# A last expert in plain fp32 by tile, two sums on GpSimd, and gate rows in three transfers, in an attention, expert and retrieval kernel on eight cores

## The chip, the cores and the metric

The kernel runs on all eight cores of one Trainium2 chip, each with one sequence of 256 tokens of 128 features; nothing is exchanged between the cores. Each core has TensorE (PE in the profile, its weight loads PEld), VectorE (DVE), ScalarE (ACT), GpSimd (POOL) and SyncE (SP), each with its own program; they meet through semaphores. The metric is the device time of the slowest core in microseconds: 77.57, the median of three runs (77.51 to 77.61).

## The reference

A feed-forward part with attention and eight gated experts, a retrieval part, and the same feed-forward part again:

```python
x = x + 0.5 * ffn(layernorm(x))
x = x + retrieval(layernorm(x))
x = x + 0.5 * ffn(layernorm(x))

def ffn(x):                       # 256 x 128 per core
    q, k, v = x @ Wq + bq, x @ Wk + bk, x @ Wv + bv
    x = x + softmax(q @ k.T / sqrt(128)) @ v @ Wo + bo
    gates = softmax(x @ Wg + bg)                  # 8 experts
    hmid = relu(x @ W1[e] + b1[e])                # 128 -> 512, each expert
    return x + sum_e gates[:, e] * (hmid @ W2[e] + b2[e])

def retrieval(x):                 # decayed, strictly later positions
    w = decay ** max(s - t - 1, 0) * (s > t)
    return ((x * q_scale) @ (x * k_scale).T * w) @ x * out_scale
```

All data is fp32.

## The kernel before

The columns of a sequence are kept as two tiles of 128 tokens; tile 1 comes first everywhere (`ORDER`). The kernel runs in two stages (`PHASES`, `k` 0 and 1), one for each feed-forward part, with the retrieval between them. A stage is an attention (`attention`), and then the experts as 16 pairs: expert `e` has the pairs 2e and 2e+1, each of 256 of its 512 hidden features. For each pair TensorE does the `up` matmuls (W1), ScalarE adds the bias and takes the ReLU (`relu`), and TensorE does the `down` matmuls (W2), four pairs behind (`LAG`). Two pairs of an expert make up its sum over 512 features in a bank of PSUM. VectorE then multiplies that by the gate (`gate`) and adds it to `facc` (`add`).

A matmul of fp32 operands goes through TensorE in several passes. So most matmuls are done in a split form: an operand is rounded to fp32r (`hi`), what is left is a second fp32r number (`lo`), and three matmuls (`wlo*hhi`, `whi*hhi`, `whi*hlo`) take the place of one. The splits have to be made: `whi` by casts on ScalarE (`cast_w_hi`) or by a transfer that converts, `wlo` by a subtraction on GpSimd (`split_w_lo`, 128 x 512 each), `hhi` by ScalarE or VectorE (`hi`), `hlo` by VectorE (`lo`). `MODE` says for each pair whether its `down` is split (IN_BANK, IN_SBUF) or plain fp32 (WHOLE). In stage one the pairs 0 to 3 and 15 are WHOLE before.

Each engine's program is written out by hand. On VectorE a round of the expert loop is `lo` of a pair and then, by the table `GATE_AT`, the gate and the addition of an expert. On ScalarE it is `relu`, `hi`, and by the table `CASTS_AT` casts of weights for later experts. The gates' softmax (`gate_shift`, `gate_exp`, `gate_norm`) stands near the start of a stage; the gates are then transposed, written to DRAM and read back with each expert's row spread over all partitions (`gbc`, the gate rows).

After the last expert of stage one TensorE folds (`fold`): it transposes the sum back to rows and centres it, each for the sum without the last expert (`facc`) and for the last expert (`end_gated`). VectorE takes mean and variance of the rows (`stats`, `mv`), and the retrieval follows as one chain over TensorE, ScalarE and VectorE. Stage two's attention scales, transposes and goes on in the same way; `ub` there is the residual column with a bias, 128 x 256 in SBUF, on VectorE.

Names that recur: `wvo` is Wv times Wo, made in the attention of stage one; `nmx` the negative row maximum of the scores; `ex` their exponential; `zF` the attention's result, the experts' input; `gts` the normalised gates; `squares` the squares that give the norm of stage two.

## Time and profile before

| | |
|---|---|
| median of three runs | 77.57 us |
| the profiled execution | 77.69 us |
| its span, from the first to the last instruction | 75.9 us |
| spans of the eight cores | 75.3 to 75.9 us |
| granted TensorE clock, all cores | 1.000 |
| VectorE busy | 53.6 us (71%) |
| ScalarE busy | 52.9 us (70%) |
| GpSimd busy | 27.0 us (36%) |

The profile is of one execution, on its slowest core; 1.79 us of that execution lie outside the span. Times in a row count from the start of the span. Matmuls are pipelined: the start of one to the start of the next is what it costs, while the duration beside it holds its latency. A fp32 matmul has two records.

### The profile page before, as it was taken

To read this page: it belongs to the slowest core of one execution; us is meant where nothing else is said; L and a number is where in the kernel's file an instruction comes from. 1 tells how busy PE (TensorE), PEld (TensorE's weight loads), DVE (VectorE), ACT (ScalarE), POOL (GpSimd) and SP (SyncE) were. 2 spreads that over 40 slices of the span, in tenths; PEclk is the share of its full clock that TensorE was granted. 3 is DMA by queue.
4 is the path that set the end of the run, shared out by engine and by line. 5 is a ranking of instruction groups with operands and counts; after the bars stand their busy time and mean duration, and the time that the engine had idled before them with its cause. 6 is when DMAs were issued, how large, how long until landed. Compare 5 with 4: busy or idle time off the path is not lost.

```text
span 75.9 us, 1586 instructions; the slowest of 8 cores (75.3 to 75.9 us)
## 1 busy us (share of the span) xinstructions
PE 71.7 (94%) x531; PEld 66.0 (87%) x531; DVE 53.6 (71%) x144; ACT 52.9 (70%) x139; POOL 27.0 (36%) x39
## 2 busy tenths in 40 slices
PE   5999999999999999998999999899999999999960
PEld 2388988879999999996988997799999999999950
DVE  1257578590099598999778677777757689999960
ACT  0562653999999999999244638149999999995000
POOL 6223000299999998299354560000000000000000
DMA  0999899996019917920000000000004810000002
GB/s 3 166 198 205 274 328 358 309 334 272 4 50 186 359 66 211 272 78 0 0 0 0 0 0 0 0 9 0 0 4 164 337 52 9 0 0 4 0 0 69
DMA packets 3207, 8.20 MB, mean 108 GB/s; under 512 B 496, under 2 KB 1408, under 8 KB 3200
## 3 DMA queue, kind: packets, MB, share of 16 engines
q1 hardware_dynamic: 2480, 6.90, 30.4%
q0 software_dynamic: 288, 1.05, 5.0%
q10 hardware_dynamic: 432, 0.16, 0.8%
q8 instruction: 4, 0.07, 0.3%
q14 instruction: 3, 0.02, 0.1%
HBM read 7.96 MB, written 0.15 MB: 107 GB/s over the span
## 4 chain that ended last, share of the span: by engine, by line
PE 84%; DVE 8%; issue 4%; ACT 1%; DVEq 0%; ACTq 0%
PE up_ps L415 8%; PE up_ps L416 7%; PE up_ps L421 7%; PE down_ps L469 7%; PE up_ps L402 7%; PE down_ps L466 6%; PE down_ps L465 6%; PE down_ps L453 6%; PE up_ps L531 4%; PE up_ps L309 3%; PE down_ps L339 3%; DVE down_ps L847 2%; PE up_ps L374 2%; DVE hlo L817 2%; PE down_ps L359 2%
## 5 line engine op out<-in xcount | busy, mean ns | idle before, releaser
L993 POOL TENSOR_TENSOR wlo<-wraw,whi 128x512 fp32r<-128x512 f32 (+1 forms) x16 | 19.6, 1257 | 9.5 <-ACT whi L569 7.8
L630 ACT ACTIVATE hF<-up_ps,pcol 128x256 f32<-128x256 f32 x42 | 17.3, 474 | 3.0 <-PE up_ps L402 2.5
L415 PE MATMUL up_ps<-zhi,wlo 128*128 128x256 f32 x54 | 15.9, 294 | 0.0
L416 PE MATMUL up_ps<-zhi,whi 128*128 128x256 f32 x54 | 15.0, 278 | 0.0
L421 PE MATMUL up_ps<-zlo,whi 128*128 128x256 f32 x54 | 14.9, 277 | 0.0
L469 PE MATMUL down_ps<-hlo,whi 128*128 128x256 f32 x50 | 14.4, 288 | 0.3 <-DVE hlo L817 0.2
L465 PE MATMUL down_ps<-hhi,wlo 128*128 128x256 f32 x50 | 14.0, 281 | 0.0
L466 PE MATMUL down_ps<-hhi,whi 128*128 128x256 f32 x50 | 14.0, 280 | 0.0
L817 DVE TENSOR_TENSOR hlo<-hF,hhi 128x512 fp32r<-128x512 f32 x14 | 9.7, 689 | 2.9 <-ACT hhi L637 1.6
L415 PEld LDWEIGHTS up_ps<-zhi,wlo 128*128 128x128 f32 x54 | 10.2, 188 | 0.2
L416 PEld LDWEIGHTS up_ps<-zhi,whi 128*128 128x128 f32 x54 | 10.1, 188 | 0.1
L421 PEld LDWEIGHTS up_ps<-zlo,whi 128*128 128x128 f32 x54 | 10.1, 188 | 0.0
L469 PEld LDWEIGHTS down_ps<-hlo,whi 128*128 128x128 f32 x50 | 9.4, 188 | 0.8 <-DVE hlo L817 0.8
L466 PEld LDWEIGHTS down_ps<-hhi,whi 128*128 128x128 f32 x50 | 9.4, 188 | 0.0
L465 PEld LDWEIGHTS down_ps<-hhi,wlo 128*128 128x128 f32 x50 | 9.4, 188 | 0.0
L630 ACT ACTIVATE up_ps<-up_ps,pcol 128x256 f32<-128x256 f32 x22 | 8.8, 439 | 0.0
L817 DVE TENSOR_TENSOR hlo<-up_ps,hhi 128x512 fp32r<-128x512 f32 x11 | 7.6, 689 | 1.3 <-ACT hhi L637 0.9
L569 ACT CAST whi<-wraw 128x512 fp32r<-128x512 f32 (+1 forms) x12 | 7.0, 603 | 0.0
L847 DVE SCALAR_TENSOR_TENSOR down_ps<-down_ps,pcol,gbc 128x256 f32<-128x256 f32 x14 | 6.8, 485 | 0.0
L637 ACT CAST hhi<-hF 128x512 fp32r<-128x512 f32 x10 | 6.2, 619 | 0.3
L402 PE MATMUL up_ps<-zF,wraw 128*128 128x128 f32 (+1 forms) x28 | 5.3, 335 | 0.3 <-DVE zF L787 0.3
L453 PE MATMUL down_ps<-hF,wraw 128*128 128x256 f32 x20 | 5.1, 378 | 0.0
(166 smaller groups left out, 127.6 us busy)
## 6 DMA issues: line engine op xcount, KB each, us to landing
wraw<-experts SPq DMA_DIRECT2D x8, 512.0 KB, 10.1
gbc<-gate_rows SPq DMA_DIRECT2D x4, 512.0 KB, 5.4
whi<-experts POOLq DMA_DIRECT2D x2, 512.0 KB, 5.5
shp<-decay_shapes SPq DMA_DIRECT2D x1, 192.0 KB, 6.2
wattn<-attn_weights SPq DMA_DIRECT2D x1, 132.0 KB, 3.9
wattn<-attn_weights SPq DMA_DIRECT2D x1, 128.0 KB, 3.7
xs<-x_rows SPq DMA_DIRECT2D x1, 64.0 KB, 2.4
xs<-x_rows ACTq DMA_DIRECT2D x1, 64.0 KB, 2.6
```

Of the source, the lines that this page charges most:

```text
L402: last = pe.matmul(dst, wraw[:, e, 0, tile(d)], zF[:, tokens], start=True, stop=True)
L415: pe.matmul(dst, w1lo[:, e, tile(d)], zhi[:, :], start=True, stop=False)
L416: pe.matmul(dst, w1hi[:, e, tile(d)], zhi[:, :], start=False, stop=False)
L421: last = pe.matmul(pair_bank(k, p)[:, i * SEQ:(i + 1) * SEQ], w1hi[:, e, tile(d)], zlo[:, :], start=False, stop=True)
L453: last = pe.matmul(dst, wraw[:, e, 1, tile(d)], kept(k, p)[:, i * SEQ:(i + 1) * SEQ], start=(d == 0), stop=(d == DQ - 1))
L465: pe.matmul(dst, w2lo[:, e, tile(d)], hhi[:, slot(k, p), cols], start=(d == 0), stop=False)
L466: pe.matmul(dst, w2hi[:, e, tile(d)], hhi[:, slot(k, p), cols], start=False, stop=False)
L469: last = pe.matmul(dst, w2hi[:, e, tile(d)], hlo[:, slot(k, p), cols], start=False, stop=(d == DQ - 1))
L630: act.activation(h, up, ACT.Relu, bias=pcol[:, COL_B1 + n:COL_B1 + n + 1]).then_inc(relu_done, 1)
L817: dve.tensor_tensor(hlo[:, slot(k, p), :], h, hhi[:, slot(k, p), :].bitcast(F32), ALU.subtract).then_inc(lo_done, 1)
L847: dve.scalar_tensor_tensor(out=gated[e % 4], in0=down_ps[e % 4][:, 0:SEQ], scalar=pcol[:, COL_B2 + e:COL_B2 + e + 1], in1=gbc[:, e, :], op ...
L993: pool.tensor_tensor(wlo[:, e, n, cols], wraw[:, e, n, cols], whi[:, e, n, cols].bitcast(F32), ALU.subtract).then_inc((w1lo_done, w2lo_don ...
```

## The change

1. The gate rows are fetched in three transfers (experts 0 and 1, 2 and 3, 4 to 7) instead of two halves.
2. Pair 14 of stage one becomes WHOLE as pair 15 is: no `hi` on ScalarE, no `lo` on VectorE, no `whi` and `wlo` of expert 7's W2. The last expert's `down` is done by tile (`end_downs`): first all four blocks of 128 features for tile 1, then for tile 0, each into a bank of its own, and VectorE gates each tile when it is done (`finish`).
3. The gates' products of experts 4 and 5 of stage one go to SBUF (`late_gated`) and GpSimd adds them to `facc`.
4. The fold goes tile by tile, with all four matmuls of a tile together.
5. In the attention of stage one `wvo` is computed ahead of the scores.
6. The cast of expert 2's W1 stands behind the gates' exponential on ScalarE, not ahead of it.
7. GpSimd: the memsets at the start move to VectorE, the two converting transfers become one, the mask of the decay is one instruction instead of two, the row scale is made by tile. The splits of experts 0 and 1 move behind the work for the retrieval: one before the rows of stage two's input are made, three behind.

```diff
-GATE_HALVES = 2
+GATE_PARTS = ((0, 2), (2, 4), (4, 8))
+LAST_PART = 4
...
-MODE = ((WHOLE,) * WHOLE_UP + (IN_BANK,) * (NPAIR - 1 - WHOLE_UP) + (WHOLE,),
+MODE = ((WHOLE,) * WHOLE_UP + (IN_BANK,) * (NPAIR - PPE - WHOLE_UP) + (WHOLE,) * PPE,
...
-CAST_AHEAD_OF_GATES = (2, 0)
-CASTS_AT = {0: ((2, 1),), 1: ((3, 0),), ...
-            5: ((6, 0),), 6: ((6, 1),), 9: ((7, 0),), 10: ((7, 1),)}
+ON_POOL = (4, 5)
+CASTS_AT = {0: ((2, 0), (2, 1)), 1: ((3, 0),), ...
+            5: ((6, 0),), 6: ((6, 1),), 9: ((7, 0),)}
...
 # SyncE
-                for i in range(GATE_HALVES):
-                    es = slice(i * NE // GATE_HALVES, (i + 1) * NE // GATE_HALVES)
-                    sp.dma_start(gbc[:, es, :], gate_rows[k, es, :].partition_broadcast(P)).then_inc(gbc_in[i], 16)
+                for i, (first, end) in enumerate(GATE_PARTS):
+                    sp.dma_start(gbc[:, first:end, :], gate_rows[k, first:end, :].partition_broadcast(P)).then_inc(gbc_in[i], 16)
...
 # TensorE
+                if k == 0:
+                    pe.wait_ge(wattn_in, 16)
+                    pe.matmul(up_ps[1][:, 0:P], wvT, wo, start=True, stop=True).then_inc(wvo_ready, 1)
                 for n, i in enumerate(ORDER):
...
+            def end_downs():
+                e = NE - 1
+                pe.wait_ge(sum_done, e - 3)
+                for t in (1, 0):
+                    for d in range(DQ):
+                        p = NPAIR - PPE + d // PAIR
+                        if t == 1 and d % PAIR == 0:
+                            pe.wait_ge(relu_done, PAIR * (p + 1))
+                        cols = slice((d % PAIR) * SEQ + t * P, (d % PAIR) * SEQ + (t + 1) * P)
+                        last = pe.matmul(end_down_ps[t], wraw[:, e, 1, tile(d)], kept(0, p)[:, cols], start=(d == 0), stop=(d == DQ - 1))
+                    last.then_inc(down_ready, 1)
...
                     pe.matmul(fold_ps[t], facc[:, tile(t)], half_ident[:, :], start=True, stop=False)
-                pe.matmul(center_ps[1], metric[:, :], facc[:, tile(1)], start=True, stop=False)
-
-                for n, t in enumerate(ORDER):
                     pe.wait_ge(end_gate_done, n + 1)
                     pe.matmul(fold_ps[t], end_gated[:, tile(t)], half_ident[:, :], start=False, stop=True).then_inc(fold_ready, 1)
-                    if t == 0:
-                        pe.matmul(center_ps[0], metric[:, :], facc[:, tile(0)], start=True, stop=False)
+                    pe.matmul(center_ps[t], metric[:, :], facc[:, tile(t)], start=True, stop=False)
...
 # VectorE
+                dst = late_gated[:, ON_POOL.index(e), :] if k == 0 and e in ON_POOL else gated[e % 4]
...
-                            if e < NE - 3:
+                            if e < NE - 3 and not (k == 0 and e in ON_POOL):
                                 add(k, e)
...
 # GpSimd
-            for e in DMA_CASTS:
-                cast_w_hi(e)
-            for e in range(CASTS_AHEAD_OF, NE):
-                split_w_lo(e)
-            split_w_lo(0)
-            split_w_lo_part(1, 0)
+            pool.dma_start(whi[:, first, :, :], experts[:, first, :, :]).then_inc(whi_in, 16)
+            split_w_lo_part(NE - 1, 0)
+            for i, e in enumerate(ON_POOL):
+                pool.wait_ge(sum_done, e)
+                pool.wait_ge(gate_done, e + 1)
+                pool.tensor_tensor(facc[:, :], late_gated[:, i, :], facc[:, :], ALU.add).then_inc(sum_done, 1)
...
+            for n, t in enumerate(ORDER):
+                pool.wait_ge(var_done, TL + n + 1)
+                pool.tensor_scalar(var_eps[:, t:t + 1], mv[:, 1, t, 1:2], EPS, None, ALU.add).then_inc(eps_done, 1)
+                pool.wait_ge(eps_done, n + 1)
+                pool.tensor_tensor(rstd[:, 1, t:t + 1], var_eps[:, t:t + 1], mhalf[:, t:t + 1], ALU.pow).then_inc(row_scale_done, 1)
+            split_w_lo_part(0, 0)
             pool.wait_ge(xcT_ready, TL)
             for t in ORDER:
                 pool.wait_ge(sq_done[t], 1)
                 pool.tensor_scalar(xs[:, t, :], xs[:, t, :], mv[:, 1, t, 0:1], None, ALU.add).then_inc(rows_done, 1)
-            split_w_lo_part(1, 1)
+            split_w_lo_part(0, 1)
+            split_w_lo(1)
```

How the instructions stand. First TensorE, at the end of stage one: the `down` of the last pairs and the first matmuls of the fold, before.

```order
L465 MATMUL down_ps<-hhi,wlo 128x256
L466 MATMUL down_ps<-hhi,whi 128x256
L469 MATMUL down_ps<-hlo,whi 128x256
L453 MATMUL down_ps<-hF,wraw 128x256 x2
L488 MATMUL down_ps<-half_ident,facc 128x128 x2
L489 MATMUL up_ps<-facc,metric 128x128
L493 MATMUL down_ps<-half_ident,end_gated 128x128
L496 MATMUL up_ps<-end_gated,metric 128x128
```

The first three are the end of pair 14, the fourth is pair 15. The same place now:

```order
L472 MATMUL down_ps<-hlo,whi 128x256
L485 MATMUL down_ps<-hF,wraw 128x128 x4
L485 MATMUL up_ps<-hF,wraw 128x128 x4
L504 MATMUL down_ps<-half_ident,facc 128x128
L506 MATMUL down_ps<-half_ident,end_gated 128x128
L507 MATMUL up_ps<-facc,metric 128x128
L508 MATMUL up_ps<-end_gated,metric 128x128
```

The row ahead of the new matmuls is the last of pair 13; both pairs of expert 7 are now the eight fp32 matmuls of one tile each.

VectorE, in the last rounds of stage one before: `hlo` of the pairs 12, 13 and 14 with the gates of the experts 4, 5 and 6 (the numbers behind names are banks).

```order
L817 TENSOR_TENSOR hlo<-up_ps0,hhi 128x512
L847 SCALAR_TENSOR_TENSOR down_ps0<-down_ps0,pcol,gbc 128x256
L862 TENSOR_TENSOR facc<-down_ps0,facc 128x256
L817 TENSOR_TENSOR hlo<-up_ps1,hhi 128x512
L847 SCALAR_TENSOR_TENSOR down_ps1<-down_ps1,pcol,gbc 128x256
L817 TENSOR_TENSOR hlo<-up_ps2,hhi 128x512
L862 TENSOR_TENSOR facc<-down_ps1,facc 128x256
L847 SCALAR_TENSOR_TENSOR down_ps2<-down_ps2,pcol,gbc 128x256
```

And now:

```order
L827 TENSOR_TENSOR hlo<-up_ps0,hhi 128x512
L859 SCALAR_TENSOR_TENSOR late_gated<-down_ps0,pcol,gbc 128x256
L827 TENSOR_TENSOR hlo<-up_ps1,hhi 128x512
L859 SCALAR_TENSOR_TENSOR late_gated<-down_ps1,pcol,gbc 128x256
L859 SCALAR_TENSOR_TENSOR down_ps2<-down_ps2,pcol,gbc 128x256
```

Two additions and the `hlo` of pair 14 have left VectorE; the additions stand on GpSimd now.

ScalarE at the start of the experts of stage one, before: the ReLU of pair 0, a cast of weights, the gates' exponential, the second cast.

```order
L630 ACTIVATE hF<-up_ps,pcol 128x256 x2
L569 CAST whi<-wraw 128x512
L641 ACTIVATE lex<-lsh 128x16
L569 CAST whi<-wraw 128x512
L630 ACTIVATE hF<-up_ps,pcol 128x256 x2
```

And now:

```order
L642 ACTIVATE hF<-up_ps,pcol 128x256 x2
L653 ACTIVATE lex<-lsh 128x16
L581 CAST whi<-wraw 128x512 x2
L642 ACTIVATE hF<-up_ps,pcol 128x256 x2
```

The exponential has passed the first cast.

## Rows read from the trace of the kernel before

**Rows 1.** The page's busy times: engine, busy us, share, instructions.

```profile
PE 71.7 (94%) x531; PEld 66.0 (87%) x531; DVE 53.6 (71%) x144; ACT 52.9 (70%) x139; POOL 27.0 (36%) x39
```

**Rows 2.** The chain that ended last: start us, us, what.

```profile
35.38 0.70 DVE hlo L817
...
71.24 0.89 PE down_ps L506 x8
```

**Rows 3.** TensorE's timeline, end of stage one: start us, us, instruction, [idle before].

```profile
33.71 0.28 PE L465 MATMUL down_ps<-hhi,wlo 128*128 128x256 f32 x1
...
34.40 0.28 PE L465 MATMUL down_ps<-hhi,wlo 128*128 128x256 f32 x1
...
35.04 0.39 PE L469 MATMUL down_ps<-hlo,whi 128*128 128x256 f32 x1 [0.24 <-DVE hlo L817]
...
36.12 0.39 PE L469 MATMUL down_ps<-hlo,whi 128*128 128x256 f32 x1
...
36.70 1.02 PE L453 MATMUL down_ps<-hF,wraw 128*128 128x256 f32 x4
37.56 0.61 PE L488 MATMUL down_ps<-half_ident,facc 128*128 128x128 f32 x4
...
39.39 0.40 PE L521 MATMUL up_ps<-rqT,total 128*128 128x128 f32 x2
```

**Rows 4.** VectorE's timeline, last rounds of stage one.

```profile
33.96 0.43 DVE L862 TENSOR_TENSOR facc<-down_ps,facc 128x256 f32<-128x256 f32 x1
34.30 0.68 DVE L817 TENSOR_TENSOR hlo<-up_ps,hhi 128x512 fp32r<-128x512 f32 x1
...
35.38 0.69 DVE L817 TENSOR_TENSOR hlo<-up_ps,hhi 128x512 fp32r<-128x512 f32 x1
```

**Rows 5.** ScalarE's timeline, second half of stage one.

```profile
29.54 0.41 ACT L569 CAST whi<-wraw 128x256 fp32r<-128x256 f32 x1
...
33.35 0.59 ACT L637 CAST hhi<-up_ps 128x512 fp32r<-128x512 f32 x1
```

**Rows 6.** GpSimd's timeline, stage one.

```profile
14.67 12.49 POOL L993 TENSOR_TENSOR wlo<-wraw,whi 128x512 fp32r<-128x512 f32 x10 [7.52 <-ACT whi L569]
...
30.02 0.74 POOL L993 TENSOR_TENSOR wlo<-wraw,whi 128x256 fp32r<-128x256 f32 x1 [0.29 <-ACT whi L569]
```

**Rows 7.** Timelines of TensorE, VectorE and ScalarE, attention of stage one.

```profile
8.04 0.39 PE L343 MATMUL up_ps<-wattn 128*128 128x128 f32 x2
...
8.91 0.42 DVE L761 TENSOR_REDUCE nmx<-down_ps 128x1 f32<-128x256 f32 x1 [0.24 <-PE down_ps L339]
...
9.37 0.47 ACT L607 ACTIVATE ex<-down_ps,nmx 128x256 f32<-128x256 f32 x1
```

**Rows 8.** Timelines of VectorE, ScalarE and TensorE, gates of stage one.

```profile
13.94 0.17 DVE L827 TENSOR_TENSOR lsh<-lg,nlmx 128x16 f32<-128x16 f32 x1
...
13.91 0.62 ACT L569 CAST whi<-wraw 128x512 fp32r<-128x512 f32 x1
14.41 0.22 ACT L641 ACTIVATE lex<-lsh 128x16 f32<-128x16 f32 x1
...
16.24 0.36 PE L415 MATMUL up_ps<-zhi,wlo 128*128 128x256 f32 x1
```

**Rows 9.** The line of `gts`, both stages: duration ns min/median/max, first and last start.

```profile
L838 DVE TENSOR_TENSOR gts<-lex,lrc x2: 169/532/895, 15.1 to 52.7; 128x16 f32<-128x16 f32 x2
```

**Rows 10.** Timelines of GpSimd and VectorE, retrieval and attention of stage two.

```profile
40.08 0.73 POOL L1037 TENSOR_TENSOR rstd<-var_eps,mhalf 128x2 f32<-128x2 f32 x1
...
43.70 1.27 POOL L993 TENSOR_TENSOR wlo<-wraw,whi 128x512 fp32r<-128x512 f32 x1
...
42.07 0.29 DVE L934 SCALAR_TENSOR_TENSOR squares<-xs 128x128 f32<-128x128 f32 x1
...
44.72 0.41 DVE L755 TENSOR_SCALAR ub<-uT,bvo 128x256 f32<-128x256 f32 x1
...
45.38 0.88 DVE L761 TENSOR_REDUCE nmx<-down_ps 128x1 f32<-128x256 f32 x2 [0.26 <-PE down_ps L339]
```

80 lines of the change are left out of this document (37 added, 43 removed).

## The prediction

> **What bounds the kernel now.** I read the page's busy times first, then the chain of waits, then the timelines of the stretches that the diff touches. TensorE is busy 94% of the span [rows 1], so an edit pays only if it removes matmul time or a hole in TensorE's row. Most of the span is a stream without holes. The reader is to see one place where it is not: towards the end of stage one the chain leaves TensorE and runs through VectorE's `hlo` [rows 2]. In the timeline of TensorE one pair of the split form takes 0.69 us (33.71 to 34.40), but the two pairs from 34.40 on take until 36.70, 2.30 us instead of 1.38 [rows 3]. The missing 0.92 us are two waits for `hlo`, of pairs 13 and 14: TensorE's third matmul starts at 35.04 and at 36.12, just when the `hlo` that VectorE began at 34.30 and 35.38 are done [rows 3, 4]. VectorE is late there since each of its rounds holds `hlo`, a gate and an addition, back to back.
>
> **The change, part by part.**
>
> *Last expert of stage one in plain fp32.* Pair 14 loses its `hi` on ScalarE, its `hlo` on VectorE and six matmuls. Before, the last two pairs are 0.69 of split matmuls and 0.86 of fp32 ones (36.70 to 37.56), 1.55 us. Now they are eight fp32 matmuls of 128 columns. Four of these take 0.89 us at the end of the kernel [rows 2], so eight take 1.78: +0.23 us on TensorE. In exchange the wait of pair 14 has no cause left. The activations that they read come from ScalarE, which loses a `hi` (0.59 us as the one at 33.35, [rows 5]) ahead of the last one, so they are ready.
>
> *Sums of experts 4 and 5 on GpSimd.* VectorE loses the addition at 33.96, which spaced its `hlo` of pair 13 by 0.34 us (33.96 to 34.30) [rows 4]. ScalarE loses the half cast at 29.54 (0.41 us, of which 0.1 overlaps its neighbours), ahead of the `hi` of pair 13, which ends at 33.94 [rows 5]. With the addition alone gone, `hlo` of pair 13 starts at 33.96 and ends at 34.65; with ScalarE's gain and the earlier start of the stage (below) it starts near 33.6 and ends near 34.3. TensorE wants it at 34.63 (34.40 plus two steps of 0.115). So between 0.05 and nothing is left of this wait, and I take the whole 0.92 us as gone. GpSimd's own price: a 256-column two-input operation takes 0.74 us there [rows 6]. Expert 5's gate ends 1.08 us after the start of `hlo` 13 (34.30 to 35.38 in rows 4, one `hlo` and one gate), at about 34.7; plus 0.1 to hand over and 0.74, the sum is there at 35.55. The next reader, the addition of expert 6, stands behind a gate that waits for pair 13's matmuls (end near 35.06, plus 0.2, plus 0.48: 35.75). Hidden by 0.2 us; if GpSimd were 0.4 slower, 0.2 would show on VectorE, and TensorE would still not see it, as it has the eight matmuls until 36.8.
> The Trainium skill (GPSIMD Engine Reference, section 4.1, Engine selection) speaks against this move: elementwise additions belong on VectorE, GpSimd being some two times slower with two inputs. By VectorE's 0.43 for the same shape [rows 4] that gives an estimate of 0.86 us, 0.1 more than the row; the sum would not change, because the addition has left the path.
>
> *Fold by tiles.* Before, TensorE goes from 37.56 to 39.39 with eight fp32 matmuls of 0.22 [rows 3]: 1.83 for 1.78 of work. Now tile 1 was gated while tile 0 was multiplied, so the 0.05 goes. Everything that starts the retrieval (variances, `rqT`) hangs on its end.
>
> *Attention of stage one: `wvo` ahead of the scores.* TensorE now does `wvo` (0.22 us, at 8.04 before [rows 7]) while it waits for `qT`, so the second pair of scores comes 0.22 earlier. VectorE waited 0.24 for them (maximum at 8.91), and ScalarE's exponential at 9.37 follows it. That one cannot start before the first exponential and its sum step are through, 0.20 earlier. From there on transposes, copies and `zn` follow one another; I take -0.18 us. Ends: 0 (the other tile decides) and -0.22.
>
> *Cast of expert 2 behind the gate's exponential.* The exponential can start when `lsh` is done (13.94 + 0.17, [rows 8]), at 14.15; the cast follows in 0.12 steps as before, 14.27 to 14.89, 0.36 later than now. GpSimd's first split, at 14.67 before [rows 6], starts at 15.03 and takes 1.27 (it steps by 1.25): done at 16.31 against 15.94. TensorE's first split matmul, at 16.24 [rows 8], now waits for it until about 16.39: +0.15 us, on the path, since the stream behind it is full until 34.4. Ends: 0 and +0.36. All later splits come with over 0.5 us in hand.
> The gain of this edit lies on VectorE. `gts` takes 0.17 us in stage two and 0.90 in stage one [rows 9], where it started at 15.1 and ended, at 16.0, as GpSimd's operation did. Now it comes 0.26 earlier, ahead of GpSimd. TensorE asks for it only right ahead of the matmul at 16.24, behind a row of fp32 ones, so the path gains nothing.
>
> *At no cost.* The three transfers of the gate rows: the same bytes, one more issue on SyncE; VectorE waits for none before, and the third is first read four gates after the first. The memsets on VectorE lie in its wait for the input, and the identity is not asked for until the warming matmuls are over. GpSimd's one larger weight transfer is read only after stage one. The `row_scale` by tile makes two pows of one of 0.73 us, which ended at 40.81 [rows 10]; the first is over before the second variance comes, so the end is near 39.9 now (40.81 less 0.77, and 0.15 for the smaller pow), and its reader stands just ahead of `squares`.
>
> *Splits of experts 0 and 1 behind stage one.* One now stands between the row scale and the rows, three behind. The last ends near 46.7 (43.70 less 0.77, plus three steps of 1.25), 5 us ahead of stage two's `gts` (52.7, [rows 9]), around which they are first read. But two operations of VectorE now have GpSimd beside them. `squares` (42.07 before, 41.30 now) falls where the first split ends, at 39.9 and 1.27, 41.17; it loses up to 0.2 if that is late. `ub` at 44.72 had GpSimd's 43.70 to 44.97 beside it before too, and took 0.41 [rows 10]; now further splits follow that one. Taken at 0, ends 0 and +1.0 (rival below).
> The rule behind this stands in the Trainium skill (SBUF — State Buffer, SBUF: two separate sides): an operation of VectorE with two SBUF inputs or in a two-port mode, and one of GpSimd, lock the same port pair, the first holding it to its end. By that rule the trace agrees: `gts` waited 0.73 us (0.90 less 0.17).
>
> **Sum.** -0.18 + 0.15 - 0.92 + 0.23 - 0.05 = -0.77 us. The profiled span is 75.9 and its execution took 77.69, so 1.79 lie outside and stay; that execution is 0.12 above the median 77.57, from which I count: 76.8 us.
>
> **Rivals.**
> *`ub` misses its turn (slower).* If at the end of a split GpSimd's next one takes the ports before VectorE's waiting `ub`, this waits another 1.25 us. Behind it stand the maxima at 45.38, with 0.26 of idle ahead [rows 10], and the whole softmax: +0.99, so 77.8. It decides as soon as the next split is queued at 44.97 (less the shift), which is now the case. For it: the queue without a gap. Against it: in stage one `gts` waited with nine splits queued and got its turn after the first [rows 6, 9]. 6%.
> *Only half of the hole closes.* `hi` or `hlo` of pair 13 is as late as before, because ScalarE, not VectorE, sets the pace (its `hi` at 33.35 came a step before `hlo`). Then 0.45 stays: 77.25. Against it: the half cast lies ahead. 14%.
> *The front gives nothing.* No gain in attention and the full 0.36 for the cast: 0.39 worse, 77.2. For it: the cast's path has no slack, and tile 1's chain did not get earlier. 14%.
> *More than forecast.* The cast costs nothing and attention brings 0.22: 76.6. 16%.
> The forecast itself, 76.65 to 77.0, has 50%.
>
> **How the numbers follow.** The range 76.4 to 77.4 takes in all but the slow rival and a tail below. About 0.2% (0.16 us) is what a measurement can tell from no change. Faster: the forecast, the gain above it and nearly all of the two half cases, 0.84. Within 0.2%: 0.08, from two rivals together or half of the `ub` wait. Slower: 0.08.
>
> **What would show it.** TensorE's row from the last split pair to the first retrieval matmul has no wait for `hlo`, and the way from the start of pair 13 to the end of the fold shrinks from 4.99 to 4.25 us. `zF` of stage one comes 0.18 earlier, the first split matmul only 0.03. `gts` takes 0.17. `ub` takes 0.41 and the maxima of stage two follow at once. Wrong it would be if `ub` took over 1 us, if TensorE still waited over 0.2 for `hlo`, or if GpSimd's sums were waited for.

## The result, and the profile after

The changed kernel takes 77.36 us, the kernel before in the same comparison 77.59 us (medians of 19 runs each). The ratio is 0.9974, with a 95% interval of 0.9963 to 0.9985: faster by 0.26%, or 0.2 us, where 0.77 us was forecast. The time lies inside the forecast's range, but the gain is under a third of what was said. Two slow executions of the changed kernel (79.14 and 86.31 us) are left out of the ratio, and four kernels below (one copy more; before with two casts fewer; memsets back and two copies; the first run of the cast first with two copies) met only slow ones, with the granted clock of one or both dies lowered, so that from these four only the time outside the spans is used, which for the kernel before stood there at 1.74 us, as elsewhere.

An execution's time is the span of its slowest core and something outside it. That something was taken as a constant of 1.79 us. It isn't one:

| | time | slowest span | outside the span |
|---|---|---|---|
| before | 77.59 | 75.9 | 1.74 (1.69 to 1.78) |
| after | 77.36 | 75.3 | 2.05 (1.97 to 2.11) |
| difference | -0.23 | -0.6 | +0.30 |

All are medians. The span and the time outside of before are those of 19 other executions of it, whose median time was 77.66, so the last two columns of its row do not add up to 77.59.

So the cores got through 0.6 us earlier, and 0.30 us of it was given back where no row of the trace stands.

The page of after, where [rows 1] stood before:

```profile
span 75.4 us, 1596 instructions; the slowest of 8 cores (74.5 to 75.4 us)
...
PE 71.4 (95%) x537; PEld 65.9 (87%) x537; DVE 51.9 (69%) x145; ACT 52.0 (69%) x137; POOL 27.4 (36%) x36
...
PE 93%; DVE 2%; issue 1%; ACT 0%; DVEq 0%
```

The last line is the chain by engine. `hlo`, the piece on VectorE in [rows 2], is not among its pieces any more. VectorE and ScalarE are less busy by 1.7 and 0.9 us, TensorE only by 0.3. And ScalarE has 137 instructions in place of 139: that number will matter.

TensorE's timeline at the end of stage one, to be read against [rows 3]:

```profile
34.66 0.28 PE L468 MATMUL down_ps<-hhi,wlo 128*128 128x256 f32 x1
...
35.36 1.05 PE L485 MATMUL down_ps<-hF,wraw 128*128 128x128 f32 x8
36.25 1.06 PE L485 MATMUL up_ps<-hF,wraw 128*128 128x128 f32 x8
37.14 0.39 PE L504 MATMUL down_ps<-half_ident,facc 128*128 128x128 f32 x2
...
38.93 0.39 PE L533 MATMUL up_ps<-rqT,total 128*128 128x128 f32 x2
```

Pair 13 now takes 0.70 us (34.66 to 35.36) without a wait, the two groups of eight fp32 matmuls 0.89 each, the fold 1.79. From the start of pair 13 to the first retrieval matmul it is 4.27 us, where 4.99 stood before and 4.25 was forecast.

The timelines of VectorE and ScalarE there, for [rows 4] and [rows 5]:

```profile
33.96 0.69 DVE L827 TENSOR_TENSOR hlo<-up_ps,hhi 128x512 fp32r<-128x512 f32 x1
34.57 0.48 DVE L859 SCALAR_TENSOR_TENSOR late_gated<-down_ps,pcol,gbc 128x256 f32<-128x256 f32 x1
...
37.34 0.35 DVE L894 SCALAR_TENSOR_TENSOR end_gated<-up_ps,pcol,gbc 128x128 f32<-128x128 f32 x1 [0.51 <-PE up_ps L485]
...
33.27 0.59 ACT L649 CAST hhi<-up_ps 128x512 fp32r<-128x512 f32 x1
33.75 1.58 ACT L642 ACTIVATE hF<-up_ps,pcol 128x256 f32<-128x256 f32 x4
```

`hlo` ends at 34.65, and TensorE wants it at 34.89: it is there. VectorE now waits for TensorE (0.51 us), not the other way round. ScalarE goes from the `hi` of pair 13 straight into its last four activations.

GpSimd's timeline, and VectorE's in stage two, for [rows 6] and [rows 10]:

```profile
34.10 0.73 POOL L1033 TENSOR_TENSOR facc<-late_gated,facc 128x256 f32<-128x256 f32 x1 [4.20 <-DVE late_gated L859]
35.19 0.73 POOL L1033 TENSOR_TENSOR facc<-late_gated,facc 128x256 f32<-128x256 f32 x1 [0.35 <-DVE late_gated L859]
...
40.20 1.28 POOL L1004 TENSOR_TENSOR wlo<-wraw,whi 128x512 fp32r<-128x512 f32 x1
...
43.27 3.77 POOL L1004 TENSOR_TENSOR wlo<-wraw,whi 128x512 fp32r<-128x512 f32 x3
...
41.61 0.29 DVE L945 SCALAR_TENSOR_TENSOR squares<-xs 128x128 f32<-128x128 f32 x1
...
44.20 0.49 DVE L765 TENSOR_SCALAR ub<-uT,bvo 128x256 f32<-128x256 f32 x1
44.86 0.88 DVE L771 TENSOR_REDUCE nmx<-down_ps 128x1 f32<-128x256 f32 x2 [0.17 <-PE down_ps L345]
```

The sums take 0.73 each and nobody waits for them. `ub` takes 0.49 us with three splits queued beside it, and VectorE is idle for 0.17 before the maxima: the slow rival, in which `ub` loses a whole split, did not happen.

The front, for [rows 7] and [rows 8] (ScalarE, GpSimd, VectorE and TensorE):

```profile
14.08 0.22 ACT L653 ACTIVATE lex<-lsh 128x16 f32<-128x16 f32 x1
14.20 1.12 ACT L581 CAST whi<-wraw 128x512 fp32r<-128x512 f32 x2
...
14.95 12.48 POOL L1004 TENSOR_TENSOR wlo<-wraw,whi 128x512 fp32r<-128x512 f32 x10 [7.58 <-ACT whi L581]
...
14.73 0.17 DVE L848 TENSOR_TENSOR gts<-lex,lrc 128x16 f32<-128x16 f32 x1
...
15.16 1.07 DVE L813 TENSOR_TENSOR dcy<-dcy 128x1 f32<-128x1 f32 x1
...
16.47 0.37 PE L418 MATMUL up_ps<-zhi,wlo 128*128 128x256 f32 x1
```

`gts` comes ahead of GpSimd's first split and takes 0.17 us instead of 0.90 [rows 9]; the small `dcy` behind it takes 1.07 in its place, and nobody waits for that. But the split starts at 14.95 instead of 14.67, ends near 16.22, and TensorE's first split matmul follows at 16.47.

**The span cut into pieces.** One profiled core can't tell 0.1 us, as the fronts of the cores differ by up to 1.0 us. But behind the front the pieces up to stage two's split matmuls are the same on all eight cores of before, and of after, to within 0.07 us, and the last one to 0.15. This table is worked out from TensorE's rows, each number the median over the eight cores of one trace: the start of the first expert matmul (on `zF`), from there to the first split matmul, to the fold's first matmul, to the first on `rqT`, to stage two's first split matmul, and to the end of the span.

| | `zF` matmul | to split | to fold | to `rqT` | to split, stage two | to the end |
|---|---|---|---|---|---|---|
| before | 11.34 | 4.34 | 21.32 | 1.83 | 11.05 | 25.55 |
| after | 11.29 | 4.62 | 20.67 | 1.79 | 10.99 | 25.54 |
| difference | -0.05 | +0.28 | -0.65 | -0.04 | -0.06 | 0 |
| forecast | -0.18 | +0.15 | -0.69 | -0.05 | 0 | 0 |

In sum -0.52 against -0.77, and the +0.30 outside behind it. Three differences are to be explained: the cast, the attention, and the time outside.

### The profile page after: what moved, and what is told of

It is laid out like the page before. It is cut to its first block, busy times and chain, and to the rows that moved or that the text cites. A ratio compares the mean times of both kernels' runs of the same rounds, so it can differ in the third digit from the quotient of the medians.

```text
span 75.4 us, 1596 instructions; the slowest of 8 cores (74.5 to 75.4 us)
## 1 busy us (share of the span) xinstructions
PE 71.4 (95%) x537; PEld 65.9 (87%) x537; DVE 51.9 (69%) x145; ACT 52.0 (69%) x137; POOL 27.4 (36%) x36
## 4 chain that ended last, share of the span: by engine, by line
PE 93%; DVE 2%; issue 1%; ACT 0%; DVEq 0%
PE up_ps L418 9%; PE up_ps L419 8%; PE up_ps L424 8%; PE down_ps L472 8%; PE down_ps L469 7%; PE down_ps L468 7%; PE up_ps L405 7%; PE down_ps L456 5%; PE up_ps L543 4%; PE up_ps L312 3%; PE down_ps L345 3%; PE up_ps L377 2%; PE down_ps L362 2%; PE up_ps L354 1%; PE up_ps L537 1%; PE up_ps L485 1%
## 5 line engine op out<-in xcount | busy, mean ns | idle before, releaser
L1004 POOL TENSOR_TENSOR wlo<-wraw,whi 128x512 fp32r<-128x512 f32 x15 | 18.8, 1285 | 8.0 <-ACT whi L581 8.0
L642 ACT ACTIVATE hF<-up_ps,pcol 128x256 f32<-128x256 f32 x44 | 17.9, 472 | 3.0 <-PE up_ps L405 2.5
L472 PE MATMUL down_ps<-hlo,whi 128*128 128x256 f32 x48 | 13.6, 283 | 0.0
L468 PE MATMUL down_ps<-hhi,wlo 128*128 128x256 f32 x48 | 13.5, 281 | 0.0
L469 PE MATMUL down_ps<-hhi,whi 128*128 128x256 f32 x48 | 13.4, 280 | 0.0
L642 ACT ACTIVATE up_ps<-up_ps,pcol 128x256 f32<-128x256 f32 x20 | 8.0, 439 | 0.0
L827 DVE TENSOR_TENSOR hlo<-up_ps,hhi 128x512 fp32r<-128x512 f32 x10 | 6.9, 687 | 1.3 <-ACT hhi L649 0.9
L581 ACT CAST whi<-wraw 128x512 fp32r<-128x512 f32 x11 | 6.4, 613 | 0.0
L859 DVE SCALAR_TENSOR_TENSOR down_ps<-down_ps,pcol,gbc 128x256 f32<-128x256 f32 x12 | 5.8, 485 | 0.5 <-PE down_ps L472 0.5
L820 DVE CAST hhi<-up_ps 128x512 fp32r<-128x512 f32 x3 | 2.0, 683 | 4.8 <-ACT up_ps L642 4.8
```

The lines of the kernel that those rows point to most:

```text
L468: pe.matmul(dst, w2lo[:, e, tile(d)], hhi[:, slot(k, p), cols], start=(d == 0), stop=False)
L469: pe.matmul(dst, w2hi[:, e, tile(d)], hhi[:, slot(k, p), cols], start=False, stop=False)
L472: last = pe.matmul(dst, w2hi[:, e, tile(d)], hlo[:, slot(k, p), cols], start=False, stop=(d == DQ - 1))
L581: act.copy(whi[:, e, n, :], wraw[:, e, n, :]).then_inc((w1hi_done, w2hi_done)[n][e], 1)
L642: act.activation(h, up, ACT.Relu, bias=pcol[:, COL_B1 + n:COL_B1 + n + 1]).then_inc(relu_done, 1)
L827: dve.tensor_tensor(hlo[:, slot(k, p), :], h, hhi[:, slot(k, p), :].bitcast(F32), ALU.subtract).then_inc(lo_done, 1)
```

## The experiments

The theory after the result: the span's pieces follow from the cast order, `wvo`, the last expert and the sums, each by itself; the time outside the span comes from something that the change does to a program, not to the work. The rival: it comes from the transfers that the change splits or joins.

**The transfers: gate rows in two, weights in two.**

```diff
-GATE_PARTS = ((0, 2), (2, 4), (4, 8))
+GATE_PARTS = ((0, 4), (4, 8))
```

> The changed kernel with the gate rows in two transfers again. Seen so far: the span of the changed kernel is 0.5 us shorter than before's, but the time outside the span is 2.05 us against 1.79, in every one of its runs. Theory A, the third transfer (four instructions of a queue more, two on SyncE) makes the time outside longer: here it falls to about 1.8 and the median goes to about 77.1. Theory B, it comes from GpSimd's program (the single converting transfer, or the other order): it stays at 2.05 and the median near 77.35. The span stays at 75.3 under both.

Measured: 77.31 us, ratio 0.9948 (0.9928 to 0.9967); 2.03 outside, slowest span 75.3.

```diff
-            pool.dma_start(whi[:, first, :, :], experts[:, first, :, :]).then_inc(whi_in, 16)
+            for e in DMA_CASTS:
+                pool.dma_start(whi[:, e, :, :], experts[:, e, :, :]).then_inc(whi_in[e], 16)
```

> The changed kernel with the two converting weight transfers on GpSimd again instead of the single one. Theory A (third gate transfer): the time outside the span stays at 2.05, median 77.35. Theory B (GpSimd's single transfer): it falls to 1.8 and the median to about 77.1.

Measured: 77.37 us, ratio 0.9955 (0.9938 to 0.9972); 2.04 outside, span 75.3. Neither transfer has a part in it: with either back, the time outside stays at 2.03 or 2.04. The rival has fallen.

**The cast of expert 2 ahead of the gates' exponential again.**

```diff
-CASTS_AT = {0: ((2, 0), (2, 1)),
+CASTS_AT = {0: ((2, 1),),
...
+                    if k == 0 and p == 0:
+                        cast_w_hi(2, 0)
                     if p == 0:
                         gate_exp(k)
```

> The changed kernel with the first cast ahead of the gates' exponential again, as before. In the trace of the changed kernel the first split matmul starts at 16.47, 0.3 us later than the matmuls ahead of it allow. Theory A, it waits for GpSimd's first split, which waits for this cast: the split starts 0.3 us earlier, the matmul at about 16.2, and the time falls by 0.25 to 0.3, to about 77.1. Theory B, TensorE's stream is not what sets the end of stage one, and the 0.3 is absorbed before its end: no change, 77.35. gts takes 0.9 us again under both.

Measured: 77.13 us, ratio 0.9931 (0.9908 to 0.9954); 2.03 outside, slowest span 75.1. Its timelines of ScalarE, GpSimd, VectorE and TensorE:

```profile
13.69 0.62 ACT L581 CAST whi<-wraw 128x512 fp32r<-128x512 f32 x1
14.19 0.22 ACT L653 ACTIVATE lex<-lsh 128x16 f32<-128x16 f32 x1
...
14.44 6.22 POOL L1006 TENSOR_TENSOR wlo<-wraw,whi 128x512 fp32r<-128x512 f32 x5 [7.18 <-ACT whi L581]
...
14.85 0.89 DVE L850 TENSOR_TENSOR gts<-lex,lrc 128x16 f32<-128x16 f32 x1
...
16.01 0.36 PE L418 MATMUL up_ps<-zhi,wlo 128*128 128x256 f32 x1
```

From the first expert matmul to the first split matmul it is 4.32 us on the median core, 4.62 in the changed kernel: the cast order costs 0.30 us, all on the path. `gts` is back at 0.89 us, and TensorE hardly minds. Its two transposes of `gts` stand right ahead of the first split matmul. In before, here, and in after:

```profile
16.02 0.09 PEld L480 LDWEIGHTS down_ps<-ident_t,gts 128*8 128x8 f32 x2 [0.25 <-DVE gts L838]
16.03 0.38 PE L480 MATMUL down_ps<-ident_t,gts 128*8 128x128 f32 x2
...
15.80 0.38 PE L496 MATMUL down_ps<-ident_t,gts 128*8 128x128 f32 x2
...
15.95 0.38 PE L496 MATMUL down_ps<-ident_t,gts 128*8 128x128 f32 x2
```

In before and here they wait for `gts` and start 0.06 us behind its end. That is 4.13 and 4.11 us after the first expert matmul (medians of the eight cores), and in after, where `gts` is early, 4.10. So the late `gts` costs TensorE 0.01 to 0.03 us. The first split matmul then follows the transposes at once in before and here, at 0.21 us. Only in after does it wait for the split: it starts 0.52 us behind the transposes and 0.26 us behind the end of GpSimd's split, on all eight cores. The exchange was a bad one: it took away a wait worth 0.03 us at most, and brought one of 0.3 us that the whole stream pays. The Trainium skill (SBUF — State Buffer, SBUF: two separate sides) has GpSimd and a VectorE operation with two SBUF inputs lock the same port pair; by that rule, the trace agrees in all three kernels: whichever small operation meets GpSimd's split takes 0.9 to 1.1 us (`gts` and the `dcy` behind it here and in before, only that `dcy` in after).

The profile of this kernel also has its first expert matmul at 11.07, 0.22 earlier. That isn't the cast, which comes later. It is TensorE's first transposes of `u`, 274 ns against 415 on core 2, with the granted clock shown as 1.00 in both. Cores of one and the same kernel differ in it, and why is not settled.

**`wvo` back between the scores.**

```diff
-                if k == 0:
-                    pe.wait_ge(wattn_in, 16)
-                    pe.matmul(up_ps[1][:, 0:P], wvT, wo, start=True, stop=True).then_inc(wvo_ready, 1)
                 for n, i in enumerate(ORDER):
...
+                    if k == 0 and n == 0:
+                        pe.wait_ge(wattn_in, 16)
+                        pe.matmul(up_ps[1][:, 0:P], wvT, wo, start=True, stop=True).then_inc(wvo_ready, 1)
```

> The changed kernel with wvo behind the first pair of scores again. Theory A, moving it ahead has brought only 0.06 us, because the first context product waits for tile 1's copy, which did not get earlier: zF of tile 0 moves from 12.02 to 12.08 and the time by 0.06, not to be told from no change. Theory B, it brought the forecast 0.18 and the late input of the profiled run hid it: the time rises by 0.18.

Measured: 77.38 us, ratio 0.9966 (0.9950 to 0.9981); 2.05 outside, span 75.3; the first expert matmul at 11.34, 0.05 later than in after. So this edit is worth 0.05 us. Why, after shows (VectorE, ScalarE):

```profile
8.22 0.87 DVE L771 TENSOR_REDUCE nmx<-down_ps 128x1 f32<-128x256 f32 x2 [0.66 <-PE down_ps L345]
...
11.02 0.29 DVE L793 TENSOR_TENSOR zn<-up_ps,inv_sum 128x128 f32<-128x128 f32 x1
...
9.14 0.47 ACT L619 ACTIVATE ex<-down_ps,nmx 128x256 f32<-128x256 f32 x1
...
9.78 0.37 ACT L622 COPY attnT<-down_ps 128x256 f32<-128x256 f32 x1
```

The two maxima now follow one another without a wait, and the second exponential comes 0.23 earlier than before (9.14, against 9.37 in [rows 7]). But `zn` came 0.05 earlier, and no more. The first tile to go through is the one whose exponential did not move, and its transposes, its copy `attnT` and its sum set the time of `zn`.

**The memsets on GpSimd again.**

```diff
+            pool.memset(ident, 1.0).then_inc(ones_set, 1)
+            pool.memset(eps[:, :], EPS).then_inc(eps_set, 1)
...
+            pool.memset(mhalf[:, :], -0.5).then_inc(mhalf_set, 1)
+            pool.memset(euler[:, :], math.e).then_inc(euler_set, 1)
```

(and the same four taken from VectorE)

> The changed kernel with the four small memsets of the start on GpSimd again, as before. The time outside the span is 1.74 us in 19 runs of before and 2.03 to 2.05 in every run of the changed kernel, with two or three gate transfers, one or two weight transfers. Theory A, it comes from the start: VectorE's first instruction there, or GpSimd waiting for it. Then it falls to 1.74 here and the median by 0.3, to about 77.1. Theory B, it comes from elsewhere (the last expert's form, GpSimd's later work): it stays at 2.04 and the median at 77.35. The span stays at 75.3 under both.

Measured: 77.66 us, ratio 1.0013 (0.9990 to 1.0036); 2.29 outside, span 75.4. Behind the first expert matmul the pieces of the span are those of after. A miss for both theories: four instructions that lie in idle time of the start made the kernel 0.25 us slower, and outside the span. The edit gives GpSimd four instructions (36 to 40) and takes four from VectorE (145 to 141). Four more on GpSimd alone are tried below, in the kernel before; four fewer on VectorE alone were not tried.

**The sums of experts 4 and 5 on VectorE again.**

```diff
-ON_POOL = (4, 5)
+ON_POOL = ()
...
-                if k:
-                    add(k, NE - 3)
+                add(k, NE - 3)
```

> The changed kernel with the sums of experts 4 and 5 on VectorE again. Theory A, they were what made hlo of pair 13 late: it starts 0.34 us later, at about 34.3, ends at 35.0, TensorE wants it at 34.9 and waits some 0.1 to 0.3 us: the time rises by that, to 77.5 to 77.7. Theory B, the loss of pair 14's work on ScalarE and VectorE alone closes the hole: no change, 77.35. Theory C of the time outside the span: if GpSimd's two additions make it longer, it falls to 1.74 here.

Measured: 77.67 us, ratio 1.0005 (0.9983 to 1.0028); 2.01 outside, span 75.6. From the first split matmul to the fold it is 20.95 us on the median core, 20.67 in after: +0.28, on all eight cores. TensorE and VectorE on its slowest core:

```profile
34.21 0.28 PE L468 MATMUL down_ps<-hhi,wlo 128*128 128x256 f32 x1
34.33 0.28 PE L469 MATMUL down_ps<-hhi,whi 128*128 128x256 f32 x1
34.65 0.39 PE L472 MATMUL down_ps<-hlo,whi 128*128 128x256 f32 x1
34.88 0.28 PE L468 MATMUL down_ps<-hhi,wlo 128*128 128x256 f32 x1
...
33.57 0.42 DVE L874 TENSOR_TENSOR facc<-down_ps,facc 128x256 f32<-128x256 f32 x1
33.91 0.68 DVE L827 TENSOR_TENSOR hlo<-up_ps,hhi 128x512 fp32r<-128x512 f32 x1
```

The steps between these four matmuls are 0.12, 0.32 and 0.23 where 0.12 is the rule: the third matmul of pair 13 waits for an `hlo` that stood behind the addition and ends at 34.59. No idle is marked in these rows; the wait is found only in the starts. With the last expert in its new form, the sums on GpSimd are thus worth 0.28 us, although each takes 0.73 there and 0.42 here. The Trainium skill (GPSIMD Engine Reference, section 4.1, Engine selection) sends elementwise additions to VectorE. By that rule the sums would stay on VectorE, which is this kernel, 0.28 us slower.

**The last expert in the form of before.**

```diff
-MODE = ((WHOLE,) * WHOLE_UP + (IN_BANK,) * (NPAIR - PPE - WHOLE_UP) + (WHOLE,) * PPE,
+MODE = ((WHOLE,) * WHOLE_UP + (IN_BANK,) * (NPAIR - 1 - WHOLE_UP) + (WHOLE,),
...
-            5: ((6, 0),), 6: ((6, 1),), 9: ((7, 0),)}
+            5: ((6, 0),), 6: ((6, 1),), 9: ((7, 0),), 10: ((7, 1),)}
```

(with its fold, its gating and its `down` in the split form again; the sums stay on GpSimd)

> The changed kernel with expert 7 of stage one in before's form: pair 14 split, pair 15 in fp32 for both tiles at once, the fold in before's order, the half cast and half split back. The sums of experts 4 and 5 stay on GpSimd. Theory A, the last expert's form and the sums together closed the hole of 0.92 us, and the hlo of pair 14 waits on ScalarE's pace: from the start of pair 13 to the end of the fold it takes 4.6 to 4.8 us against 4.27, the time rises by 0.3 to 0.5, to 77.7 to 77.9. Theory B, the sums alone closed it: 4.1 us (it has 0.23 less on TensorE), the time falls to 77.15. If this form makes the time outside the span longer, that falls to 1.74.

Measured: 77.97 us, ratio 1.0037 (1.0019 to 1.0056); 1.73 outside, span 76.25. Two things follow. From split to fold it is 21.31 us, what it was before (21.32): the sums alone close nothing, as long as pair 14 has a split form. TensorE, VectorE and ScalarE on the slowest core:

```profile
36.25 0.39 PE L471 MATMUL down_ps<-hlo,whi 128*128 128x256 f32 x1 [0.23 <-DVE hlo L830]
...
35.51 0.69 DVE L830 TENSOR_TENSOR hlo<-up_ps,hhi 128x512 fp32r<-128x512 f32 x1 [0.25 <-ACT hhi L652]
...
34.82 0.59 ACT L652 CAST hhi<-up_ps 128x512 fp32r<-128x512 f32 x1
```

Here TensorE waits for `hlo`, `hlo` waits 0.25 us for the `hi`, and ScalarE works without a gap. In the kernel before the two engines were level at this place (ScalarE, VectorE):

```profile
34.69 0.59 ACT L637 CAST hhi<-up_ps 128x512 fp32r<-128x512 f32 x1
...
34.90 0.48 DVE L847 SCALAR_TENSOR_TENSOR down_ps<-down_ps,pcol,gbc 128x256 f32<-128x256 f32 x1
```

The `hi` ends at 35.28 and VectorE's gate at 35.38, when `hlo` starts [rows 4]; in this kernel too `hlo` starts 0.1 behind the end of the `hi`. So with VectorE relieved ScalarE is the limit of pair 14, while that of pair 13 was VectorE; the change had to relieve both. And the time outside is 1.73 again: it is with this part that the 0.30 us come and go. This kernel has 139 instructions on ScalarE and 531 on TensorE, as before has; after has 137 and 537.

Its span is longer than that of before by the cast order's 0.28 and by 0.11 between `rqT` and stage two's split matmuls (11.16 us, 10.99 in after). The second comes from `squares`, which falls into the split behind the row scale (GpSimd, VectorE):

```profile
41.24 1.28 POOL L1008 TENSOR_TENSOR wlo<-wraw,whi 128x512 fp32r<-128x512 f32 x1
...
42.20 0.46 DVE L948 SCALAR_TENSOR_TENSOR squares<-xs 128x128 f32<-128x128 f32 x1
```

It takes 0.46 to 0.47 us on all eight cores, against 0.29 in before and in after. This is the loss of up to 0.2 us that the prediction named for a late split; in after the split ends at 41.48, ahead of `squares` at 41.61.

**Masks and row scale as before.**

```diff
-            pool.affine_select(same_tile, same_tile, [[0, 2], [-1, P]], ALU.is_gt, 0.0, base=0, channel_multiplier=1
-                               ).then_inc(dmask_done, 1)
+            for n in (0, 2):
+                pool.affine_select(dpow[:, n, :], dpow[:, n, :], [[-1, P]], ALU.is_gt, 0.0, base=0, channel_multiplier=1
+                                   ).then_inc(dmask_done, 1)
```

(and one power for both tiles)

> The changed kernel with GpSimd's two masks and the joint row scale again, as before. Theory A, this work is hidden: the span stays at 75.3, and the time outside at 2.04. Theory B, GpSimd's program is what makes the time outside longer: it falls to 1.74, the median to 77.1. The split behind the row scale ends earlier or later by 0.2, so squares may be locked out for up to 0.2 us.

Measured: 77.45 us, ratio 0.9983 (0.9962 to 1.0003); 2.02 outside, span 75.4. From `rqT` to stage two's first split matmul 11.05 us, as before; 10.99 in after. The masks end at 36.38 here and are read at 39.58, so they are not it. But VectorE's first `xs` starts 0.27 us behind the end of the joint power, on all eight cores: the row scale by tile is the 0.06 that the forecast had at nothing.

**Whose instructions make the time outside?** Four kernels, each with instructions added that do no work for the output.

```diff
+                        for c in (6, 7):
+                            act.copy(dcy[:, c:c + 1], eps[:, 0:1])
```

> The changed kernel with two tiny ScalarE copies more, so that ScalarE's program has as many instructions as in the kernel before (the change took two high-half casts away). Theory A, the 0.3 us outside the span comes from ScalarE's shorter program (its place in memory or its last fetch): time outside the span falls from 2.05 to about 1.74 us, total about 77.1. Theory B, it comes from TensorE's longer program, or from GpSimd's: outside stays at 2.03 to 2.06, total 77.35 to 77.4.

Measured: 76.98 us, ratio 0.9915 (0.9885 to 0.9945); 1.71 outside, span 75.25. The page's line of busy times:

```profile
PE 71.1 (95%) x537; PEld 66.0 (88%) x537; DVE 51.9 (69%) x145; ACT 52.3 (70%) x139; POOL 27.4 (36%) x36
```

Two useless copies of 0.22 us each made the changed kernel 0.4 us faster (77.36 to 76.98), 0.34 of it outside the span, and the pieces of the span are those of after to 0.02. ScalarE is back at 139 instructions.

```diff
+        spare = sb("spare", [P, 4])
...
+            for c in range(4):
+                pool.memset(spare[:, c:c + 1], 0.0)
```

(in the kernel before)

> The kernel before with four tiny GpSimd memsets more at its start (nothing reads them). Theory A, the number of GpSimd's instructions sets time outside the span: it rises from 1.73 to about 2.0 us and the total to about 77.85, as four memsets did in the changed kernel (2.05 to 2.29). Theory B, only TensorE's or ScalarE's program counts: outside stays at 1.73, total 77.6 to 77.7.

Measured: 77.78 us, ratio 1.0012 (0.9989 to 1.0034); 1.77 outside.

```diff
+            for _ in range(6):
+                pe.matmul(up_ps[2][:, 0:1], ones[:, 0:P], ones[:, 0:1], start=True, stop=True)
```

(behind the warming matmuls of the kernel before, and then of the changed kernel)

> The kernel before with six matmuls of one column more behind the warming ones, as many as the change adds by its last expert. Theory A, TensorE's longer program makes the time outside the span: it rises from 1.73 to about 2.04 us with the span at 75.9, total about 77.9. Theory B, it is another engine's program: outside stays at 1.73, total 77.6 to 77.7.

Measured: 77.75 us, ratio 1.0015 (0.9990 to 1.0040); 1.70 outside.

> The changed kernel with the same six matmuls of one column more. If time outside the span grows with TensorE's program length in proportion (0.3 us for about six instructions), it goes from 2.05 to about 2.3 us and the total to about 77.65; if it goes by a step that has been passed, or by another engine's program, it stays at 2.03 to 2.06, total about 77.4.

Measured: 77.49 us, ratio 0.9976 (0.9959 to 0.9994); 2.04 outside. Neither TensorE's program length nor GpSimd's does it: 1.70 and 1.77 with more of either, and 2.04 unchanged in the changed kernel. ScalarE's does.

**Whether it is the count itself, and how it goes on.** First one copy in place of two.

> The changed kernel with one tiny ScalarE copy more (176 ScalarE instructions in the built program; 175 gave 2.05 us outside the span, 177 gave 1.71). If the time goes by instruction in proportion, outside is 1.87 to 1.9; if it is a step, it is 1.72 or 2.04 and nothing between.

Measured: 1.89 us outside (1.81 to 1.94). Between the two, so it isn't a step.

```diff
-                act.copy(whi[:, e, n, cols], wraw[:, e, n, cols]).then_inc((w1hi_done, w2hi_done)[n][e], 1)
+                both = slice(0, 2) if e in (5, 6) else n
+                act.copy(whi[:, e, both, cols], wraw[:, e, both, cols]).then_inc((w1hi_done, w2hi_done)[n][e], 1)
```

> The kernel before with the two high-half casts of expert 5, and the two of expert 6, made as one instruction each (175 ScalarE instructions in place of 177, the same work). Theory A, ScalarE's instruction count alone sets the 0.3 us: outside rises from 1.72 to 2.04 with the span within 0.1 of 75.9, total about 78.0. Theory B, it needs the changed kernel's other programs as well: outside stays at 1.72, total 77.6 to 77.7.

Measured: 2.03 us outside (2.00 to 2.05), where the kernel before stood at 1.74 beside it. The same work in two instructions fewer on ScalarE, and the 0.3 us are there, without any of the change. Of its page only the instruction counts matter here:

```profile
PE 74.7 (95%) x531; PEld 69.3 (88%) x531; DVE 53.9 (69%) x144; ACT 53.6 (68%) x137; POOL 26.9 (34%) x39
```

> The changed kernel with the four small memsets on GpSimd again (2.29 us outside with 175 ScalarE instructions) and two tiny ScalarE copies more. Theory A, ScalarE's count makes 0.3 us and the moved memsets a separate 0.25: outside falls to about 1.97. Theory B, the memsets cost only while ScalarE's program is at its short length: outside falls to 1.72 to 1.77, total about 77.1.

Measured: 2.26 us outside (2.02 to 2.41). Neither theory: the two copies, which took 0.34 away from after, took nothing from the kernel with the memsets on GpSimd, and its times scatter more than any other's. What the memsets cost stays open.

**The two finds together.** The cast first and two copies more ran twice:

> The changed kernel with the cast of expert 2 ahead of the gates' exponential again (worth 0.2 us of span) and two tiny ScalarE copies more (worth 0.3 us outside the span). Theory A, the two causes are apart and add up: outside 1.72, span 75.05, total 76.8, a ratio to the kernel before of about 0.989. Theory B, the copies helped by something that the cast order gives too: outside 1.72 but the span stays at 75.25, total 77.0.

Measured: 1.73 us outside.

> The changed kernel with the cast of expert 2 ahead of the gates' exponential again and two tiny ScalarE copies more. Theory A, the two causes are apart and add up: outside 1.72, span 75.05, total 76.8, a ratio to the kernel before of about 0.989. Theory B, the copies helped the span by what the cast order gives too: outside 1.72, span 75.25, total 77.0.

Measured: 76.88 us, ratio 0.9893 (0.9868 to 0.9918); 1.73 outside, slowest span 75.1. Its page:

```profile
span 75.0 us, 1598 instructions; the slowest of 8 cores (74.1 to 75.0 us)
...
PE 71.0 (95%) x537; PEld 65.4 (87%) x537; DVE 52.4 (70%) x145; ACT 52.1 (69%) x139; POOL 27.4 (37%) x36
```

Theory A: both add up. The piece to the first split matmul is 4.32 us, the time outside that of before. It is the fastest of all kernels here, 0.7 us under the kernel before and 0.5 under the changed one.

```diff
-        dcy = sb("dcy", [P, 8])
+        dcy = sb("dcy", [P, 10])
...
+                        for c in (6, 7, 8, 9):
+                            act.copy(dcy[:, c:c + 1], eps[:, 0:1])
```

> The same with four copies in place of two (179 ScalarE instructions). Theory A, the time outside falls by 0.15 us with each instruction and goes on so: outside about 1.42, total about 76.55. Theory B, 1.72 is a floor that the kernel before had reached: outside 1.70 to 1.75, total as with two copies or up to 0.1 more where a copy delays the mask's power, about 76.8.

Measured: 77.41 us, ratio 0.9973 (0.9961 to 0.9984); 1.98 outside (1.90 to 2.08), span 75.4. A miss for both: with 141 instructions on ScalarE 0.25 us are back, so the time outside reads 2.04 at 137, 1.89 at 138, 1.72 at 139 and 1.98 at 141.

But this kernel differs from the one with two copies in a second thing: `dcy` is two columns wider, and so the tiles in SBUF behind it can lie elsewhere. And TensorE's long streams are slower in it. On the median core they take 20.88 and 25.68 us, where the kernel with two copies has 20.66 and 25.52, by steps of some 0.04 in every 25 matmuls with no wait behind them. One other kernel shows the same, the kernel before with four memsets, which has the new tile `spare`. From the first split matmul of stage one to the 140th matmul behind it these two take 18.12 to 18.16 us, on all eight cores, and every other kernel with the full granted clock 17.92 to 17.97; for 150 matmuls of stage two it is 17.73 to 17.75 against 17.43 to 17.54. Of the kernels in which an edit was undone or instructions were added, only these two give a tile more room. So the slower streams do not come from ScalarE's count. That they come from where the tiles lie is not shown, as no run moves tiles alone. For the same reason the 1.98 at 141 is no clean reading of the count, although the new tile `spare` went with only 0.05 us more outside (1.72 to 1.77). (The rest of what the median core is later by is 0.28 us in front of the first expert matmul, in which the cores of one kernel differ by 0.5 us and more.)

All kernels by ScalarE's instructions:

| ScalarE | outside the span |
|---|---|
| 137 | after 2.05; two gate transfers 2.03; two weight transfers 2.04; cast first 2.03; `wvo` back 2.05; sums on VectorE 2.01; masks back 2.02; six matmuls 2.04; before with two casts fewer 2.03; memsets back 2.29 |
| 138 | one copy 1.89 |
| 139 | before 1.72 to 1.74; last expert back 1.73; two copies 1.71; before with memsets 1.77; before with matmuls 1.70; cast first and two copies 1.73; memsets back and two copies 2.26 |
| 141 | cast first and four copies 1.98 (with a wider `dcy`) |

## Why the prediction was wrong, step by step

- **"so 1.79 lie outside and stay": wrong, and the costliest step.** It rose by 0.30 us. It was the one term taken over without asking what it hangs on. The runs show that, from 137 to 139, it follows how many instructions ScalarE's program has, and the change took two high-half casts from it. That is shown in both directions: two more in the changed kernel take it away, two fewer in the kernel before bring it on. It isn't the only thing that sets this time: with the memsets on GpSimd two more on ScalarE changed nothing.
- **Cast behind the exponential: mechanism right, term mis-sized.** +0.15 forecast, +0.28 measured (0.30 by undoing it). The cast moved by 0.29 (13.91 to 14.20) and GpSimd's split by 0.28, or by 0.32 counted from the first expert matmul. The step that was mis-sized is the handover: TensorE was said to follow the end of the split at 0.08, and it follows at 0.26 (14.95 and 1.27 are 16.22, against 16.47). In before the split was not what the matmul waited for, as the prediction had it, but with a handover of 0.26 only 0.05 us was in hand there (14.67 and 1.27 are 15.94, against 16.24), not the 0.22 that the forecast counted on. The rest was paid. That TensorE got nothing from the earlier `gts` was right but for 0.03 us. The upper end, 0.36, was the near one.
- **Attention, -0.18: wrong.** -0.05 measured. The lower end, "the other tile decides", is what happened: the second exponential moved by 0.23 and the first tile's chain did not. The rival "the front gives nothing" was thus nearly the truth for these two terms together: the front came out 0.23 us longer, where 0.03 shorter was forecast.
- **The hole of 0.92: right.** It is closed; with the eight fp32 matmuls -0.65 of -0.69. The assignment to VectorE alone was half right. The runs show that pair 13's wait hung on VectorE's addition, and that at pair 14 ScalarE's `hi` was level with VectorE, so that relieving VectorE alone gained nothing. The sum came out since the change relieves both.
- **Eight fp32 matmuls, fold: right.** 1.78 (0.89 twice), and 1.79 for the fold, where 1.78 was forecast.
- **Sums on GpSimd hidden: right.** 0.73 each and not waited for, and the addition off VectorE is worth 0.28.
- **At no cost: right for both transfers.** The memsets were moved to VectorE, and undoing this costs 0.25 outside the span. The row scale by tile brought 0.06 that was set at 0; its last power ended at 40.24 (39.67 and 0.57), not near 39.9.
- **`ub` and `squares`: right for the time**, 0.49 us (0.41 was forecast, and the maxima waited for TensorE behind it) and 0.29. The slow rival didn't come. With the last expert as before, `squares` did lose 0.17.

In sum 0.13 in attention, 0.13 in the cast and 0.30 outside are missing, 0.04 in the hole, and 0.06 came unasked: -0.77 becomes -0.23.

## What to carry to other kernels

Keep the execution's time and its longest span apart in every comparison: what lies outside the span isn't a constant, and a change of 0.3% can be made or lost there by an instruction or two that do nothing. If two kernels differ in the number of an engine's instructions, and by a few tenths more or less than their spans do, add one or two idle instructions to each engine in turn before an edit is judged, and let them write where a tile already has room, so that no other tile moves. Before an operation is moved behind another for the sake of a third, ask which of them has a reader that waits: here a 0.7 us shorter `gts` brought 0.03 us at most, and a 0.3 us later cast was paid nearly in full. And where an end and a start on two engines seem unbound, measure the handover between them in a row where the one is known to wait for the other: 0.26 us, not 0.08, left nothing in hand. And a hole that one engine seems to cause may have a second engine just behind it; undoing each half of the cure tells them apart.

## What the hardware showed that was not expected

- Time outside the spans by the number of ScalarE's instructions: 2.04, 1.89 and 1.72 us at 137, 138 and 139, and 1.98 at 141 in a kernel that also has a wider tile. TensorE's (six more) doesn't matter, and GpSimd's (four more in the kernel before) by 0.05 at most. Only that it goes with the count is shown; what in the machine reads it, and whether the place of the added instructions matters, was not tried.
- Four memsets moved from VectorE to GpSimd at the start cost 0.25 us outside the span in the changed kernel, while four added on GpSimd in the kernel before cost 0.05 at most. Whether VectorE's four fewer matter was not tried. Open.
- From the end of GpSimd's split to the matmul that waits for it 0.26 us pass, on all eight cores of after; from the end of `gts` on VectorE to the transposes that wait for it 0.06, on all eight cores of before.
- Two kernels that give a tile more room run both of TensorE's streams some 0.2 us slower, on all cores and with no wait. The cause is not shown.
- Behind the front, the pieces of the span up to stage two are the same on the eight cores of before and of after to 0.07 us. Nearly all of the 0.9 us between the fastest and the slowest core of after comes ahead of the first split matmul (15.46 to 16.47).
- A wait of a few tenths can leave no idle mark in TensorE's row, as a matmul's duration holds its latency. The steps between the starts show it (0.32 instead of 0.12).
